# Shared expert of a mixture-of-experts layer: bias product over 128 rows, gates turned a batch ahead, accumulators emptied by ScalarE

**Trace summary.** The page is one execution under the profiler, slowest core; times in us unless marked ns, Lnnn a source line. Parts: engine busy times, 40 slices in busy tenths (PEclk is TensorE's granted clock), DMA queues, the critical chain, the costliest instruction groups (busy, mean ns, idle before and its releaser), DMA issues. The chain is left out here.

```text
span 960.8 us, 18628 instructions
## 1 busy us (share of the span) xinstructions
PE 813.6 (85%) x5585; PEld 607.5 (63%) x5585; DVE 612.9 (64%) x1402; ACT 520.6 (54%) x1092; POOL 421.8 (44%) x524
## 2 busy tenths in 40 slices
PE   2798824899569899999999999977198999999995
PEld 2566624889435556565555556547156999999664
DVE  5478653557459877777777777724802565678266
ACT  3366457656416477676767676664130666655420
POOL 2655467727478123333333322224477600471372
PEclk9899866999879999999999999995586999999998
DMA  5930013545344121312212131000013322332221
GB/s 147 366 108 1 20 46 112 168 134 151 117 119 140 31 99 40 105 48 88 75 56 98 43 102 36 18 1 0 28 52 95 96 69 74 96 104 67 79 68 52
DMA packets 82155, 80.45 MB, mean 84 GB/s; under 512 B 9856, under 2 KB 61758, under 8 KB 82110
## 3 DMA queue, kind: packets, MB, share of 16 engines
q1 hardware_dynamic: 73122, 62.68, 21.2%
q0 software_dynamic: 8192, 16.79, 5.8%
q10 hardware_dynamic: 796, 0.42, 0.2%
HBM read 41.06 MB, written 38.80 MB: 83 GB/s over the span
## 5 line engine op out<-in xcount | busy, mean ns | idle before, releaser
L1665 ACT ACTIVATE Pb<-ps,low 128x512 f32<-128x512 f32 x320 | 216.4, 688 | 133.7 <-PE ps L1764 87.6
L931 POOL DMA_INDIRECT YG<-yslots,slot x128 | 130.5, 1020 | 147.8 <-DMA yslots<-yb 77.7
L1543 DVE TENSOR_REDUCE m<-ps 128x4 f32<-128x1024 f32 x128 | 156.1, 1221 | 54.1 <-PE ps L1741 36.1
L1764 PE MATMUL ps<-Q,KZ 128*128 128x128 f32 (+3 forms) x512 | 172.0, 397 | 4.9 <-ACT Pb L1665 4.0
L390 POOL DMA_INDIRECT xslots<-XN,slot x128 | 124.6, 974 | 70.5 <-issue 37.5
L1474 POOL TENSOR_SCALAR_AFFINE_SELECT Pb<-Pb 128x512 f32<-128x512 f32 (+1 forms) x84 | 67.6, 804 | 190.1 <-ACT Pb L1665 189.5
L1764 PEld LDWEIGHTS ps<-Q,KZ 128*128 128x128 f32 x512 | 93.0, 192 | 81.7 <-ACT Pb L1665 55.6
L1328 PE MATMUL ps<-wdn,hb 128*128 128x128 f32 x960 | 133.9, 276 | 5.7 <-ACT hb L1132 5.4
L1135 ACT ACTIVATE hb<-ps,upb 128x128 f32<-128x128 f32 x320 | 91.2, 368 | 80.9 <-PE ps L1316 80.9
L1741 PE MATMUL ps<-KZ,Q 128*128 128x512 f32 x320 | 115.1, 438 | 14.6 <-DMA KZ<-terms 9.8
L1328 PEld LDWEIGHTS ps<-wdn,hb 128*128 128x128 f32 x960 | 120.3, 193 | 7.2 <-DVE yb L1177 6.6
(11 more groups left out here) (261 smaller groups left out, 1295.2 us busy)
## 6 DMA issues: line engine op xcount, KB each, us to landing
xt<-xslots SPq DMA_DIRECT2D x40, 256.0 KB
yslots<-yb SPq DMA_DIRECT2D x40, 256.0 KB, 2.3
terms<-high SPq DMA_DIRECT2D x32, 256.0 KB, 2.2
Q<-terms SPq DMA_DIRECT2D x128, 48.0 KB
KZ<-terms SPq DMA_DIRECT2D x128, 48.0 KB
xslots<-YG SPq DMA_DIRECT2D x2, 2560.0 KB, 11.7
terms<-low SPq DMA_DIRECT2D x16, 256.0 KB, 2.3
X<-in_L_attn_x_dram SPq DMA_DIRECT2D x4, 512.0 KB, 6.2
```

The costliest lines, as they stand in the source:

```text
L931: pool.indirect_dma_start(out=s.YG[:, TB * w + j, k, :], out_offset=None, in_=s.yslots[group][:, :], in_offset=bass.IndirectOffsetOnAxis(a ...
L1543: w = dve.tensor_reduce(top[:, :, (TB + 1, 3, TB, None, 1)[u]], ps.rearrange("p (t g k) -> p g t k", t=2, g=HG), AX.XY, ALU.max)
L1665: act.activation(Pb[:, NCH * (gg % 2) + c, :], bank(4 + c % 2), ACT.Exp, bias=s.low[:, :], scale=DH ** -0.5)\
L1764: w = pe.matmul(ps[:, col:col + T - kt * P], KZ[:, HG * gg + g, kt * P:kt * P + P], Q2[gg % 2][:, kt * P:T], start=True, stop=not masked)
```

**Old kernel.**

| | us |
|---|---|
| median of 3 runs (953.89 to 958.14) | 954.53 |
| span of the profiled execution | 960.8 |
| TensorE matmul busy | 813.6 (85%) |
| VectorE busy | 612.9 (64%) |
| ScalarE busy | 520.6 (54%) |
| POOL busy | 421.8 (44%) |

**Computes.**

```python
scores = jax.nn.sigmoid(xf @ gate_w + bias)
top_scores, top_idx = jax.lax.top_k(scores, K)                      # K = 2
top_scores = top_scores / (jnp.sum(top_scores, axis=-1, keepdims=True) + 1e-06)
w = jnp.zeros((T, E)).at[jnp.arange(T)[:, None], top_idx].add(top_scores)
hact = jax.nn.gelu(jnp.einsum('th,ehi->tei', xf, up_w) + up_b, approximate=False)
eo = jnp.einsum('tei,eih->teh', hact, down_w) + down_b
combined = jnp.einsum('teh,te->th', eo * 0.1, w)
shared = (jax.nn.gelu(xf @ sw_up + sb_up, approximate=False) @ sw_down + sb_down) * 0.1
out = (shared + combined).reshape(b, s, h)
out = out / (jnp.max(jnp.abs(out), axis=-1, keepdims=True) + 1e-06)
```

**Patch.**

- `gT` becomes two buffers of 128 rows and `down9` one of 128 rows, both cleared once by POOL (`down9` in `setup()`, where SyncE's loads into it now wait for `cst`; `gT` in `route()`, before the scatters of layer 1). Rows 9 to 127 stay zero, and the bias product runs over all 128.
- `gb` is gone: TensorE turns the gates straight from `gate9`, for the next batch after the second tile of this one. ScalarE, not VectorE, copies `psG` to `gT` and `psS` to `SH`, in an order written out among its Gelus.
- The second product of a batch now waits for `sy_read` of the batch before, and each combine for `sy_read` of its own batch. VectorE has nothing left of the shared expert but the combines.

```diff
 # setup, SyncE
+            sp.wait_ge(cst, 8)
             sp.dma_start(s.down9[0:E, :], A['L1_ffn_down_b']).then_inc(w_late, 16)
...
 # setup, POOL
+            pool.memset(s.down9[:, :], 0.0).then_inc(cst, 1)
...
 # route, POOL
             pool.memset(s.gate9[:, :, :], 1.0).then_inc(by_pool, 1)
+            for gT in s.gT:
+                pool.memset(gT[:, :], 0.0).then_inc(by_pool, 1)
             scatter(pool, s, 0, 0, ROUTE_TILES, 1)
...
 # experts, ScalarE
-            def shared(b):
-                for c in range(NC):
-                    act.wait_ge(sh_ready, NC * b + (c + 1))
-                    if c == 0 and b >= 2:
-                        act.wait_ge(sy_ready, b - 1)
-                    act.activation(s.hs[b % 2][:, c, :], psH[c % 2], ACT.Gelu, bias=...).then_inc(sg_done, 1)
+            def hidden(b, c):
...
+            def gates(b):
+                act.wait_ge(gT_ps, b + 1)
+                if b >= 2:
+                    act.wait_ge(sy_ready, b - 1)
+                act.activation(s.gT[b % 2][0:E + 1, :], psG, ACT.Identity).then_inc(gT_ready, 1)
+            def shared_out(b):
+                act.wait_ge(sy_ready, b + 1)
+                act.activation(s.SH[:, TB * b:TB * b + TB, :], psS.rearrange("p (j d) -> p j d", j=TB), ACT.Identity)\
+                   .then_inc(sy_read, 1)
+            def shared(start, end):
+                for c in range(NC):
+                    hidden(start, c)
+                gates(start)
+                for b in range(start, end):
+                    if b + 1 < end:
+                        hidden(b + 1, 0)
+                        hidden(b + 1, 1)
+                        gates(b + 1)
+                        hidden(b + 1, 2)
+                        hidden(b + 1, 3)
+                    shared_out(b)
...
 # experts, VectorE: gates() and shared() are gone
-                for b in range(GD):
-                    gates(b)
-                    shared(b)
...
-                if layer == 1 and i == BODIES - 1:
-                    gates(GD)
                 if i < BODIES - 1:
+                    if layer == 1:
+                        dve.wait_ge(sy_read, i - BODIES + LOOSE + 2)
                     combine(dve, s, sums, i - BODIES + LOOSE + 1, x_done)
             if layer == 1:
-                for b in range(GD, B):
-                    shared(b)
-                    if b + 1 < B:
-                        gates(b + 1)
-                    combine(dve, s, sums, b - GD + LOOSE, x_done)
-                for b in range(B - GD + LOOSE, B):
+                for b in range(LOOSE, B):
+                    dve.wait_ge(sy_read, b + 1)
                     combine(dve, s, sums, b, x_done)
...
 # experts, TensorE
             def gates(b):
-                pe.wait_ge(gb_ready, b + 1)
+                if b > 0:
+                    pe.wait_ge(gT_ready, b)
                 for j in range(TB):
-                    m = pe.transpose(psG[:, j * P:j * P + P], s.gb[:, j, :], s.ident[:, :])
+                    m = pe.transpose(psG[:, j * P:j * P + P], s.gate9[:, TB * b + j, :], s.ident[:, :])
...
                 if j == 0:
                     pe.wait_ge(gT_ready, b + 1)
                     pe.wait_ge(sg_done, NC * b + (NC + 2))
+                    if b > 0:
+                        pe.wait_ge(sy_read, b)
...
-                m = pe.matmul(o, s.gT[:, j * P:j * P + P], s.down9[:, :], start=False, stop=True)
+                m = pe.matmul(o, s.gT[b % 2][:, j * P:j * P + P], s.down9[:, :], start=False, stop=True)
...
                         shared_second(b, j)
-                    if b + 1 < end:
-                        gates(b + 1)
+                        if j == 1 and b + 1 < end:
+                            gates(b + 1)
```

More of the change, by code:

```diff
@@ L104, in setup @@
         SOON, LATE = len(VEC) + 8, 9
-        CONSTANTS = 20 + NG + E
+        CONSTANTS = 21 + NG + E
         @block.gpsimd
         def _(pool):
+            pool.memset(s.down9[:, :], 0.0).then_inc(cst, 1)
             pool.memset(s.ident[:, :], 0.0).then_inc(cst, 1)
@@ L115, in _ @@
             pool.memset(s.keep[:, :], 1.0).then_inc(cst, 1)
-            pool.wait_ge(cst, 7)
+            pool.wait_ge(cst, 8)
             pool.affine_select(out=s.before[:, :], in_=s.before[:, :], compare_op=ALU.is_gt, fill=0.0, base=0,
@@ L1008, in experts @@
     if layer == 1:
-        gb_ready, gT_ps, gT_ready, sh_ready, sg_done, sy_ready, sy_read, x_done, x_out = (
-            sem(n + tag) for n in ("gb_ready", "gT_ps", "gT_ready", "sh_ready", "sg_done", "sy_ready", "sy_read", "x_done", "x_out"))
+        gT_ps, gT_ready, sh_ready, sg_done, sy_ready, sy_read, x_done, x_out = (
+            sem(n + tag) for n in ("gT_ps", "gT_ready", "sh_ready", "sg_done", "sy_ready", "sy_read", "x_done", "x_out"))
     NC = F0 if layer == 0 else F1
@@ L1100, in copy_down @@
                 act.copy(down[t % RING][:, :], W2[:, bass.ds(e, 1), :].rearrange("p e f -> p (e f)")).then_inc(down_ready, 1)
-            def shared(b):
-                for c in range(NC):
-                    act.wait_ge(sh_ready, NC * b + (c + 1))
-                    if c == 0 and b >= 2:
-                        act.wait_ge(sy_ready, b - 1)
-                    act.activation(s.hs[b % 2][:, c, :], psH[c % 2], ACT.Gelu, bias=s.vec[:, SBU + c:SBU + c + 1]).then_inc(sg_done, 1)
+            def hidden(b, c):
+                act.wait_ge(sh_ready, NC * b + (c + 1))
+                if c == 0 and b >= 2:
+                    act.wait_ge(sy_ready, b - 1)
+                act.activation(s.hs[b % 2][:, c, :], psH[c % 2], ACT.Gelu, bias=s.vec[:, SBU + c:SBU + c + 1]).then_inc(sg_done, 1)
+            def gates(b):
+                act.wait_ge(gT_ps, b + 1)
+                if b >= 2:
+                    act.wait_ge(sy_ready, b - 1)
+                act.activation(s.gT[b % 2][0:E + 1, :], psG, ACT.Identity).then_inc(gT_ready, 1)
[4 more added lines that the diff above has]
+            def shared(start, end):
+                for c in range(NC):
+                    hidden(start, c)
[8 more added lines that the diff above has]
+                    shared_out(b)
             if layer == 1:
                 act.sem_inc(sg_done, 2)
-                for b in range(GD):
-                    shared(b)
+                shared(0, GD)
             if layer == 0:
@@ L1149, in _ @@
             if layer == 1:
-                for b in range(GD, B):
-                    shared(b)
+                shared(GD, B)
         @block.vector
@@ L1155, in _ @@
             dve.sem_inc(yb_ready, 2)
[L1157 to L1166, removed]
             def turned(i, r):
@@ L1952, in build @@
         s.qkT = sb("qkT", [P, 2, P])
-        s.down9 = sb("down9", [E + 1, P])
+        s.down9 = sb("down9", [P, P])
         s.up, s.down = sb("up", [P, E, F1 * P]), sb("down", [P, E * F1, P])
@@ L1975, in ffn @@
                 s.gt = fs(f"gt{layer}", [P, NT])
-                s.gate9, s.gb = fs(f"gate9{layer}", [P, NT, E + 1]), fs(f"gb{layer}", [P, TB, E + 1])
-                s.gT, s.te = fs(f"gT{layer}", [E + 1, T]), fs(f"te{layer}", [1, SLOTS], I32)
+                if layer == 1:
+                    s.gate9, s.gT = fs("gate9", [P, NT, E + 1]), [fs(f"gT{k}", [P, T]) for k in range(2)]
+                s.te = fs(f"te{layer}", [1, SLOTS], I32)
                 s.tef, s.cmp = fs(f"tef{layer}", [1, SLOTS]), fs(f"cmp{layer}", [1, max(GS), E])
```

**Estimate beforehand.** TensorE, with VectorE at batch boundaries, was taken to bound both shared stretches. Gains 11.2 + 0.8 + 4.4 = 16.4 on the profiled execution; with half the 7.5 clock term taken, 954.5 - 13 = 941.5 us, range 934.5 to 947.5.

**Effect.** Run time went down by 1.3%.

Median of four runs 942.86 us (942.42 to 944.05), against 954.85 for the kernel before beside them (953.89 to 958.14): ratio 0.9868, 95% interval 0.9839 to 0.9897. The forecast was 941.5 in 934.5 to 947.5. The profiled execution took 942.91 us, of which 941.1 are the span.

What follows compares the result with a forecast made beforehand.

Steps and rivals of the forecast that it cites:

- Bound before: Both shared stretches: TensorE, waiting for VectorE at batch boundaries, bounds them; the experts between run almost without a gap.
- Tiles: Shared expert's tiles: 128-row bias product saves 0.38 us each, mixed 2.36 to 1.98, plain 1.50 to 1.12.
- padding gives nothing: Rival on the 128-row bias product: weight load time ignores rows, so no gain there; 946.7 us, chance 0.10.
- the slack for 0.9: Before the handover: TensorE free at 726.6, tokens turned 727.5 at the earliest, so 0.9 us to spare.
- Boundaries: Between batches of the shared expert: a boundary costs about 1.5 us instead of 2.3.
- Handover: First shared stretch to experts: the token load sets it, first expert product at 729.8 instead of 741.04, 11.2 us gained.
- Clock after the handover: Start of the experts: half clock costs 1.8 us instead of 2.6, 0.8 gained.
- Tail: End of second shared stretch: POOL's gathers set it, last combine at T + 51.2 instead of T + 55.6, 4.4 gained.
- Carrying over to the median: From profiled execution to median run: gain between 16.4 and 8.9 us, half the clock term taken, 13 off 954.5.
- the 7.5 for the clock: Clock's fall at 725.6, batch 2 and after the handover: about 7.5 us of 960.8, perhaps absent from the median run.
- Rivals 2, 3 and 4: Clock falls in batch 2 or stays half into experts (0.16); ScalarE table reloads (0.04); second stretch at half clock (0.03).

Runs made afterwards that it cites:

- 9-row kernel: The changed kernel with the bias product taking only the first 9 rows of the two tables; 942.47 us, ratio 0.9865.
- the repeated run: The kernel before, no edit, measured and profiled once more; 955.2 us, ratio 1.0025, the profiled execution 954.67 us.

**Why the prediction was right, step by step.**

- **Bound before.** Right. TensorE with VectorE at the boundaries bounded both stretches; between them only the clock's 0.8 at the start of the experts moved (155.75 and 154.98).
- **Tiles.** Right: 1.98, and 2.36 again with 9 rows. The rule of the Trainium skill that the forecast weighed ("TensorE: Matmul & The Clock Gate", LDWEIGHTS), that a load takes its time by columns and not by rows, agrees with the trace for the load by itself: a pair over 9 rows took 0.29 in the 9-row kernel, over 128 rows 0.30 in the changed one. It does not carry to the tile, which changes by 0.38: the passes around a change of shape pay. The rival "padding gives nothing" was wrong as to the mechanism. As to the time it was closer than I allowed: in the changed kernel the padding is worth nothing (ratio 0.9865 without it, 0.9868 with it). The forecast named the reason at the handover, that what is saved there runs into the wait for the tokens, but took the slack for 0.9 (726.6 against 727.5). With 9 rows the first stretch got 3.9 longer and the experts start 0.3 later after it began, so the slack was about 3.5. 1.3 of the difference is that the first eight products took 6.75 us in the trace of before and 5.45 in this one. Nor did that rival's price count that a shorter wait gives clock back.
- **Boundaries.** The forecast had 1.5. From the end of the last bias product (708.76) to the next second product (709.54) it is 0.8, and the turns, which stand elsewhere, push the next product back by 0.44 (704.21 to 704.65): 1.2. The batch repeats every 8.5 (8.6 forecast), with waits of 0.8 before batches 2 and 7 (0.9), none elsewhere. No table loads between Gelu and Identity: one load stands before the first Gelu and none after. The Trainium skill ("ScalarE: Activation LUTs", the table sets) has identity in every set, and the trace agrees.
- **Handover.** Right: released by the load's DMA, first product 4.90 after the issue (4.8). VectorE makes its weight copies at 694.93 to 697.76, and the scatters beside them are 1.29 to 1.39 apart instead of 1.26: the load is issued 29.2 after the start of the stretch instead of 28.9, the 0.3 of the forecast. Forecast 729.8, came 728.43, because the whole stretch lies 1.4 earlier in that execution (694.32 against 695.76). That is not put down to the change: in the ten traces with the scatters as before the stretch starts anywhere from 692.86 to 695.91.
- **Clock after the handover.** 0.8 gained against the repeated run (154.98 for 155.75), 1.0 against the earlier trace rows (155.96); forecast 0.8. What the half clock still costs is 1.5, by the 153.44 of the 9-row kernel; forecast 1.8.
- **Tail.** The step was right, its size was off: 6.1 instead of 4.4. Two terms: four combines beside 32 gathers cost 43.89 - 39.7 = 4.2, 1.05 each, where I took 1.35. Gather by gather a combine costs about 1.0 in the kernel before too; what raised its mean to 1.35 is one gather of 2.58 us (912.22) where its like took 1.44. And the last gather landed 932.90 - 931.30 = 1.6 after POOL's instruction, where I took layer 0's 2.1.
- **Carrying over to the median.** The weakest step, and that its number came within 1.4 us is in part luck. The term in it that was mis-sized is the 7.5 for the clock. The traced execution of before was 7.9 longer than the repeated one, in these pieces: 1.6 ahead of the shared stretch, 1.4 in its first eight products (6.75 for 5.38), 4.7 in batch 2 (10.83 for 6.12 up to the SH copy), 0.2 in the experts, nothing in the tail. So batch 2 was rightly named and sized, the 1.4 was overlooked, and the 2.6 after the handover should not have been in the term: in both traced runs of the kernel before the half clock is there (24 passes in 5.22 us in the repeated one), so the 0.8 counts. The handover's 11.2, cleared of 4.7 and 1.4, is the 5.0 or 5.1 that was measured, and the median's sum without knowing the tail would have been 5.0 + 0.8 + 4.4 = 10.2. I took 13 off 954.5 by halving a term for want of a second trace, 2.8 too much, and the tail's 1.7 on the other side hid most of that: measured were 11.9.
- **Rivals 2, 3 and 4** did not occur: the clock fell at the handover, not in batch 2, and cost the 1.5 us named above, less than the forecast itself allowed for.

What the diff's three parts are worth: the padding alone about 6 (948.96), all without the padding about 12.5 (942.47), all three 12. They don't add, because the next bounds are near: without the padding SH is still last at both places, but only 0.3 us behind what the tokens allow in front and 1.4 behind what POOL's gathers allow at the end. Of the rest neither the engine that reads SH (942.05) nor the earlier turn (941.81) counts; what is common to those kernels, and missing in the kernel before, is that no gb copy stands behind the SH copy, that ScalarE copies gT into one of two buffers, and that VectorE copies its weights before the handover. These were not tried one without the other.

**What to carry to other kernels.**

Before crediting an edit with what it takes out of an engine, look for what is late next, and price the edit to that point alone: here the padding took 3.9 us out of TensorE before the handover, of which 0.3 arrived, and 6.5 in the second stretch, of which 1.4 arrived. When the bound has moved, go to the chain that sets it: one constant that brings the load forward by 2.5 us gave 4.4 on top, while in the kernel before it moved nothing at the handover and the time came out 5.5 us longer. An engine made to wait in front of a dense stretch may pay a second time through its clock; and where a profile shows a stretch at half clock, ask first whether a run near the median has it, and then compare the whole stretch, not only the piece that stands out.

**What the runs showed that I had not expected.**

- The same kernel ran its batch 2 at granted clock 1.00 in one profiled execution and partly at 0.51 in another, with spans of 952.9 and 960.8. The changed kernel's ten runs lie between 940.69 and 946.16; only two of them have a trace, and neither shows it.
- After a wait of 3.78 us the 24 first passes took 4.46 us (granted clock 0.65), after a wait of 0.69 they took 2.92 (1.00). In the kernel before they took 5.22 after two idle pieces, 0.78 and 2.66, and with the padding alone 5.46 after two shorter ones, 1.44 and 1.87 (granted clock 0.50): one long wait is not needed for the fall.
- A 9-row pair between 128-row passes costs 0.38 more than the 0.22 of two like passes, 0.10 before it, 0.18 behind it and 0.10 one step later. Why is not known.
- A combine on VectorE, 5.5 us long, beside POOL's indirect gathers delays them by about 1.0 us. A single gather of 2.46 to 2.58 us instead of 0.94 comes on top, once in each trace of the kernel before and twice with the padding alone; no trace of a kernel in which VectorE does not copy the gates has one. Why is not known.
